# A new order of work in a sparse-attention and feed-forward kernel: weight transposes behind the first scores, a rotated steady slot

## The diff under test

No instruction's shape changes; calls change places. In `begin`, TensorE transposes the feed-forward weights behind the first pair's scores instead of ahead of them, the clock-keeping products go from 3 + 5 + 25 to 7 + 6 + 21, the product of the second sequence's values goes behind the scores, and VectorE takes the second pair's statistics behind its score products. In `slot`, the loop's seam moves: VectorE makes all score products of the next pair's first sequence before its second gate, and on TensorE the scores that followed them at the end of a slot stand at the start of the next one. The order in which value products are made and added is changed on POOL, VectorE and TensorE, and the orders in `end` likewise.

```diff
# VectorE, begin
                 score_products(first, 0, 1)
-                statistics_x(second, 0)
                 score_products(first, 0, 0, steps=2)
                 score_products(first, 1, 0)
                 score_products(first, 1, 2, steps=2)
+                statistics_x(second, 0)
                 statistics_x(second, 1)
...
# VectorE, slot
             def slot(f, b, c):
-                score_products(b, 0, 2)
-                score_products(b, 0, 0)
                 statistics_x(f, 0)
                 residual1(c, 0)
                 score_products(b, 1, 2)
+                score_products(b, 1, 1)
                 score_products(b, 1, 0)
-                score_products(b, 1, 1)
                 residual1(c, 1)
...
                 gate(c, 0)
+                statistics_u(c, 0)
+                value_products(b, 0, 0)
                 mix(c)
                 value_products(b, 0, 1)
-                value_products(b, 0, 0)
+                value_products(b, 1, 0)
                 value_products(b, 1, 1)
-                statistics_u(c, 0)
-                value_products(b, 1, 0)
+                score_products(f, 0, 1)
+                score_products(f, 0, 2)
+                score_products(f, 0, 0)
                 gate(c, 1)
                 statistics_u(c, 1)
-                score_products(f, 0, 1)
...
# ScalarE, begin
                 values(first, 0)
+                values(first, 1)
                 prepare_ffn_weights()
                 exponentials(first, 0)
-                values(first, 1)
                 exponentials(first, 1)
...
-                normalize_x1(first, 1)
-                relu_squared(first, 0)
-                scaled_x1(first)
 
             def slot(f, b, c):
+                relu_squared(c, 0)
+                normalize_x1(c, 1)
                 gate_tanh(c, 0)
                 transposed_x1(c, 1)
+                scaled_x1(c)
                 transposed_probabilities(b, 0)
+                transposed_probabilities(b, 1)
                 normalize_x(f, 0)
                 gate_tanh(c, 1)
-                relu_squared(c, 1)
-                transposed_probabilities(b, 1)
                 transposed_x(f, 0)
                 keys(f, 0)
+                relu_squared(c, 1)
...
                 exponentials(f, 1)
-                normalize_x1(b, 1)
-                relu_squared(b, 0)
-                scaled_x1(b)
...
# TensorE, begin
                 keys(first, 1)
+                copy_queries(1)
                 queries(first, 1)
-                copy_queries(1)
-                transpose_ffn_weights()
-                keep_clock(free, 3)
                 pe.wait_ge(k_ready, nth(first, 1))
                 values(first, 0)
-                keep_clock(free, 5)
                 pe.wait_ge(pool_const, 7)
+                scores(first, 0, 1, 1)
                 scores(first, 0, 2, 0)
                 scores(first, 0, 0, 3)
-                scores(first, 0, 1, 1)
+                keep_clock(free, 7)
+                scores(first, 1, 2, 3)
+                scores(first, 1, 0, 1)
+                scores(first, 1, 1, 0, final=True)
+                transpose_ffn_weights()
+                keep_clock(free, 6)
                 pe.wait_ge(v_ready, nth(first, 0))
                 values(first, 1)
-                scores(first, 1, 0, 1)
-                scores(first, 1, 2, 3)
-                scores(first, 1, 1, 0, final=True)
-                keep_clock(free, 25)
+                keep_clock(free, 21)
...
# TensorE, slot
             def slot(f, b, c):
+                scores(b, 0, 2, 2)
+                scores(b, 1, 1, 2)
+                scores(b, 1, 2, 1)
+                scores(b, 1, 0, 3, final=True)
                 pe.wait_ge(k_ready, nth(b, 1))
                 values(b, 1)
                 transpose_x1(c, 0)
                 ffn_keys(c, 0)
                 pe.wait_ge(v_ready, nth(b, 1))
                 ffn_gate(c, 0)
+                ffn_values(c, 0)
                 transpose_x1(c, 1)
-                ffn_values(c, 0)
                 transpose_probabilities(b)
                 pe.wait_ge(th_ready, nth(c, 0))
                 ffn_gate(c, 1)
+                add_from_dve(b, 0, 0, 1, opens=True)
                 pe.wait_ge(u_ready, nth(c, 0))
                 ffn_keys(c, 1)
-                add_from_pool(b, 0, 3, 1, opens=True)
-                add_from_dve(b, 0, 0, 2)
                 pe.wait_ge(th_ready, nth(c, 1))
                 transpose_x(f, 0)
-                ffn_values(c, 1)
+                add_from_dve(b, 0, 1, 2)
+                keys(f, 0)
...
-                scores(f, 0, 0, 3)
+                scores(f, 0, 1, 1)
                 project(b, 1)
-                scores(f, 0, 1, 1)
-                scores(f, 0, 2, 2)
-                scores(f, 1, 0, 2)
-                scores(f, 1, 2, 2)
-                scores(f, 1, 1, 3, final=True)
+                scores(f, 0, 0, 3)
...
# POOL, end
                 coef3(eighth, 1)
+                coef4(seventh, 1)
+                coef2(eighth, 1)
                 residual2(seventh, 0)
-                coef2(eighth, 1)
-                coef4(seventh, 1)
                 last_scale4(0)
```

More of the change, by code:

```diff
@@ L365, in begin @@
                 value_products(first, 0, 5)
+                value_products(first, 0, 2)
+                value_products(first, 0, 4)
+                value_products(first, 0, 1)
                 value_products(first, 0, 3)
-                value_products(first, 0, 1)
-                value_products(first, 0, 4)
-                value_products(first, 0, 2)
                 value_products(first, 0, 0)
-                value_products(first, 1, 5)
[L372 to L377, removed]
+                value_products(first, 1, 3)
+                value_products(first, 1, 1)
+                value_products(first, 1, 4)
+                value_products(first, 1, 0)
+                coef3(first, 0)
+                value_products(first, 1, 2)
+                value_products(first, 1, 5)
                 coef2(first, 0)
+                coef3(first, 1)
+                coef2(first, 1)
             def first_score_products(s, chunk):
@@ L437, in slot @@
             def slot(f, b, c):
-                coef3(c, 1)
-                coef2(c, 1)
                 normalize_probabilities(b, 0)
@@ L442, in slot @@
                 coef1(f)
+                value_products(b, 0, 5)
+                value_products(b, 1, 5)
+                value_products(b, 0, 0)
                 value_products(b, 0, 3)
-                value_products(b, 0, 2)
                 value_products(b, 0, 1)
-                value_products(b, 0, 0)
-                value_products(b, 0, 5)
-                value_products(b, 1, 0)
                 value_products(b, 0, 4)
                 value_products(b, 1, 3)
+                value_products(b, 0, 2)
+                coef4(c, 0)
                 value_products(b, 1, 4)
                 value_products(b, 1, 2)
-                value_products(b, 1, 5)
-                coef4(c, 0)
+                value_products(b, 1, 1)
                 coef3(b, 0)
-                value_products(b, 1, 1)
+                value_products(b, 1, 0)
                 coef4(c, 1)
@@ L459, in slot @@
                 residual2(c, 0)
+                coef3(b, 1)
+                coef2(b, 1)
                 residual2(c, 1)
             def end():
-                coef3(seventh, 1)
-                coef2(seventh, 1)
                 normalize_probabilities(eighth, 0)
@@ L468, in end @@
                 value_products(eighth, 0, 0)
+                value_products(eighth, 1, 2)
+                value_products(eighth, 1, 1)
                 value_products(eighth, 0, 1)
                 value_products(eighth, 1, 0)
-                value_products(eighth, 1, 1)
-                value_products(eighth, 1, 2)
                 coef4(seventh, 0)
@@ L552, in begin @@
                 value_products(first, 0, 0)
+                value_products(first, 1, 1)
+                score_products(second, 0, 2)
+                score_products(second, 0, 1)
                 value_products(first, 1, 0)
-                value_products(first, 1, 1)
-                score_products(second, 0, 1)
+                score_products(second, 0, 0)
             def stats(n, pair, s, src):
@@ L689, in slot @@
                 gate(c, 0)
+                statistics_u(c, 0)
+                value_products(b, 0, 0)
                 mix(c)
                 value_products(b, 0, 1)
-                value_products(b, 0, 0)
+                value_products(b, 1, 0)
                 value_products(b, 1, 1)
-                statistics_u(c, 0)
-                value_products(b, 1, 0)
+                score_products(f, 0, 1)
+                score_products(f, 0, 2)
+                score_products(f, 0, 0)
                 gate(c, 1)
                 statistics_u(c, 1)
-                score_products(f, 0, 1)
             def end():
-                score_products(eighth, 0, 2)
```

(163 more changed lines are left out.)

## The program it belongs to

```python
def fenwick_mask(T): ...          # token i sees i and i - 1, i - 2, i - 4, ..., i - 256

def attn(x, W_qkv, b_qkv, W_proj, b_proj):
    qkv = (x @ W_qkv + b_qkv).reshape(B, T, 3, H, Dh)
    ...
    attn = jnp.einsum('bhtd,bhsd->bhts', q, k) * scale
    attn = softmax(jnp.where(mask, attn, -inf))
    out = jnp.einsum('bhts,bhsd->bhtd', attn, v)
    return out.reshape(B, T, C) @ W_proj + b_proj

def ffn(x, W_r, W_k, W_v, mu_r, mu_k):
    x_prev = x shifted by one token
    xr, xk = mu_r * x + (1 - mu_r) * x_prev, mu_k * x + (1 - mu_k) * x_prev
    return sigmoid(xr @ W_r) * (square(relu(xk @ W_k)) @ W_v)

x = x + layernorm(attn(layernorm(x), ...))
x = x + layernorm(ffn(layernorm(x), ...))
```

## Where the time went without the edit

| what | value |
|---|---|
| median of 3 runs | 313.36 us (313.31 to 313.42) |
| the profiled execution's own time | 313.47 us |
| its span | 311.7 us |
| TensorE (PE) busy | 289.0 us, 93% |
| VectorE (DVE) busy | 272.1 us, 87% |
| POOL busy | 224.2 us, 72% |
| ScalarE (ACT) busy | 218.8 us, 70% |
| granted TensorE clock, mean | 0.992 of full speed |

### Profiler output for the unedited kernel

How to read it: one execution, slowest core, us unless ns; L and a number is a source line. 1 busy time by engine, 2 the same in 40 slices (tenths; PEclk the granted TensorE clock), 3 DMA queues, 4 the chain that set the end, 5 groups by cost and what they waited for, 6 DMA issues and landing times.

```text
span 311.7 us, 6646 instructions
## 1 busy us (share of the span) xinstructions
PE 289.0 (93%) x2213; PEld 225.5 (72%) x2213; DVE 272.1 (87%) x743; ACT 218.8 (70%) x610; POOL 224.2 (72%) x330
## 2 busy tenths in 40 slices
PE   7789999899998999899989999899989999999980
PEld 7456796488857795688749785789658884898770
DVE  5895999989998999989998999899998989697165
ACT  1341725986889679985898678966998578829870
POOL 5363595489966998499857997599839995484631
PEclk9999999999999999999999999999999999999996
DMA  6120030000130003100310013000110011000003
GB/s 168 72 99 1 2 135 3 0 1 2 74 130 0 4 7 130 67 0 0 135 67 0 0 67 124 11 0 0 67 67 0 0 67 67 2 0 2 2 1 135
DMA packets 7218, 13.33 MB, mean 43 GB/s; under 512 B 1312, under 2 KB 2080, under 8 KB 7200
## 3 DMA queue, kind: packets, MB, share of 16 engines
q1 hardware_dynamic: 5216, 8.85, 8.1%
q10 hardware_dynamic: 1984, 4.26, 3.7%
HBM read 4.72 MB, written 4.19 MB: 29 GB/s over the span
## 4 chain that ended last, share of the span: by engine, by line
PE 57%; ACT 29%; DVE 5%; POOL 4%; issue 2%; DMA 1%; DVEq 0%; POOLq 0%; ACTq 0%
PE at_ps L1029 21%; ACT yn L845 5%; ACT xn L854 5%; PE xk_ps L991 5%; ACT xn L767 4%; PE ff_ps L1085 4%; PE q_ps L997 4%; PE sc_ps L1022 4%; ACT un L767 3%; ACT prob L801 3%; PE at_ps L968 3%; PE xk_ps L1002 3%; POOL ln_rstd L401 3%; PE xk_ps L986 2%; PE at_ps L1054 2%; DVE x L642 2%
## 5 line engine op out<-in xcount | busy, mean ns | idle before, releaser
L241 POOL TENSOR_TENSOR pv<-probT,v_sb 128x512 f32<-128x512 f32 (+3 forms) x118 | 98.1, 873 | 6.0 <-ACT probT L805 5.8
L591 DVE SCALAR_TENSOR_TENSOR qk<-q_ps,b_col,k_sb 128x256 f32<-128x256 f32 (+6 forms) x178 | 95.0, 609 | 2.3 <-PE q_ps L997 0.8
L1029 PEld LDWEIGHTS at_ps<-ident,pv 128*128 128x128 f32 x640 | 72.5, 141 | 18.2 <-issue 14.2
L1029 PE MATMUL at_ps<-ident,pv 128*128 128x128 f32 x640 | 79.3, 273 | 0.1
L231 DVE TENSOR_TENSOR pv<-sc_ps,v_sb 128x512 f32<-128x512 f32 (+3 forms) x74 | 43.2, 647 | 0.0
L393 POOL TENSOR_TENSOR ln_rstd<-ln_var,minus_half 128x4 f32<-128x4 f32 x16 | 16.1, 1009 | 33.2 <-ACT xn L854 33.2
L1013 PE MATMUL sc_ps<-qk,head_sum 128*32 128x512 f32 (+1 forms) x384 | 37.8, 526 | 0.0
L420 POOL TENSOR_TENSOR prob<-prob,inv 128x640 f32<-128x640 f32 x16 | 20.5, 1291 | 16.1 <-DVE inv L611 16.1
L854 ACT ACTIVATE xn<-x,negm_c 128x128 f32<-128x128 f32 x64 | 24.9, 391 | 6.9 <-DVE x L642 6.9
L330 POOL TENSOR_TENSOR ln_rstd<-ln_veps,minus_half 128x4 f32<-128x4 f32 (+1 forms) x23 | 27.7, 1204 | 1.8
L845 ACT ACTIVATE yn<-at_ps,eps_share 128x128 f32<-128x128 f32 x64 | 22.6, 364 | 8.8 <-PE at_ps L1054 8.8
(11 more groups left out here) (116 smaller groups left out, 605.2 us busy)
## 6 DMA issues: line engine op xcount, KB each, us to landing
x_sb<-in_L_attn_x SPq DMA_DIRECT2D x16, 256.0 KB, 3.0
x_res<-x_sb ACTq DMA_DIRECT2D x8, 512.0 KB, 2.9
out<-o_sb SPq DMA_DIRECT2D x7, 512.0 KB, 2.8
out<-o_sb SPq DMA_DIRECT2D x2, 256.0 KB, 2.3
w_qkv<-in_L_attn_W_qkv SPq DMA_DIRECT2D x1, 192.0 KB, 4.5
w_proj<-in_L_attn_W_proj SPq DMA_DIRECT2D x1, 64.0 KB, 4.8
bp_all<-in_L_attn_b_proj ACTq DMA_DIRECT2D x1, 64.0 KB, 5.6
w_ffn<-in_L_ffn_W_r SPq DMA_DIRECT2D x1, 64.0 KB, 4.5
```

Of the source, the lines that this page charges most:

```text
L241: last = nc.gpsimd.tensor_tensor(pv[s][:, n, js:js + blocks, :].rearrange("p j (h d) -> p (j h) d", d=DH), probT[s][:, w, jt * H:(jt + blo ...
L591: last = nc.vector.scalar_tensor_tensor(qk[s][:, n, jt, pt], source[:, jt, pt], b_col[:, 0:1], k_sb[s][:, js, ps], ALU.add, ALU.mult)
L1029: done = nc.tensor.matmul(at_ps[s][:, jt, :], pv[s][:, m, js, :], ident2[:, P - a:2 * P - a], start=opens and jt == 0, stop=closes and jt ...
```

## A guess before measuring

The prediction took TensorE to bound the steady slot, busy 33.03 of 34.18 us. Gains of 1.5 (slots) + 1.7 (beginning) + 0.4 (end) = 3.6 us gave 309.8 us, range 306.3 to 313.4.

## Measured

New time over old: 1.0208, so slower.

The changed kernel took 319.84 us (319.82 to 320.00) against 313.36 us: 2.1% slower, ratio 1.0208 with a 95% interval of 1.019 to 1.0226. The profiled execution has a span of 318.3 us against 311.7 us, so the trace holds the whole difference.

The account below looks back on a forecast made before the run.

Parts of the forecast that it names:

- TensorE's 1.15 us of waiting per slot: Steady slot: the most a new order can give back, some 7 us over the six slots of the loop.
- The rival: Steady slot: TensorE waits 0.7 us more for the first direct value product, 4.2 us in six; 315.4 us; slower 0.16.
- VectorE "close behind": Steady slot: TensorE bounds, busy 33.03 of 34.18 us, with VectorE close behind at 32.21.
- The slot's gain of 0.25 us: Steady slot: TensorE's wait for the squared keys goes, six times 0.25 us, 1.5 us.
- The wait for the squared keys: Steady slot: TensorE's 0.2 us wait for keys, now placed ahead of a normalization on ScalarE, goes.
- The beginning: Ahead of the loop: first scores come earlier, part is given back on ScalarE, sum of the exponentials starts 1.7 us earlier.
- the first subtraction of the maximum: Beginning, VectorE: starts near 24.4 us, 3.2 us earlier, after scores that end near 24.2.
- the start of ScalarE's copies: Beginning: value copy and weight copies, ahead of the exponentials, can't start before about 26.2 us.
- The end: After the loop: the residual that moves behind the coefficients gives perhaps 0.4 us.

## Looking back

### Why the prediction was wrong

The prediction was 309.8 us, faster, with a range up to 313.4 us; the kernel took 319.84 us, 2.1% slower.

**The main cause is one function that takes twice as long at its new place.** The function is the mix: three VectorE instructions that blend two SBUF tiles for the second sequence's feed-forward keys. The change puts a statistic and a value product ahead of it on VectorE. So it runs among the value products of POOL (probabilities times values), where before it was done 0.4 us ahead of them. In the loop's six steady slots it went from 1.00 us to between 1.8 and 2.1 us, VectorE's busy time in one slot from 32.2 to 33.4 us, and TensorE waited 5.2 us in all for the mix, where it had not waited before. With nothing altered in the changed kernel but one operand of the mix, read from PSUM instead of SBUF, the mix was back at 0.99 us and the kernel at 313.91 us instead of 319.84: 5.9 of the 6.5 us. The same edit in the kernel before changed nothing (313.39 us both). The Trainium skill, SBUF — State Buffer, section "Who interferes with whom", says that a VectorE instruction with two SBUF inputs contends with a GpSimd instruction that reads SBUF, and that one with at most one SBUF input, outside the modes that use two ports, doesn't; the trace agrees, with 2.07 us for two SBUF inputs and 0.99 us for one.

**The step that failed: moved instructions were taken at their old durations.** The prediction said that no product is removed, so that a new order can only give back some of TensorE's 1.15 us of waiting per slot, or lose by new waits. It priced every moved call as if its length came with it. That holds for VectorE's other groups (none grew by more than 0.2 us in all), and fails for the one that reads two SBUF tiles beside a POOL that does the same: the mix took 14.6 us in the whole run instead of 8.7.

**The rival was named for the wrong reason.** The prediction's way to a slower kernel was 0.7 us of TensorE's waiting per slot for the first direct value product, 315.4 us. The trace of the changed kernel shows no such wait for that product; the wait, 1.0 us in the slot looked at, stands one step later, at the keys that need the mix. That this rival's time lay on the right side is luck.

**VectorE "close behind" was in truth part of the limit.** The prediction put TensorE alone as the bound, with VectorE at 32.21 of 34.18 us behind it. With the mix done twice at its old place, one operand from PSUM, so 0.9 us more of VectorE that don't depend on POOL, the kernel before went from 313.39 to 319.60 us: the slot grew by 0.77 us, 4.6 us over the six, and the rest came behind the last slot. VectorE's 2.0 us of idle time in a slot were no reserve, since they lie elsewhere, and TensorE waits (0.6 us) for a value product that VectorE makes behind the mix.

**The slot's gain of 0.25 us, 1.5 us in all, did not come.** The wait for the squared keys did go. But ScalarE now makes the normalization behind them, and TensorE waits 0.2 us for that; and VectorE waits 0.8 us per slot for the queries, at the head of the score products that the change set ahead of the second gate. With the mix's lengthening taken away (one operand from PSUM) the six slots were still 205.9 us against 205.1 us before: 0.8 us longer, not 1.5 us shorter. In one such slot of 34.23 us TensorE was idle for 0.92 us, 0.23 less than the 1.15 us of before, which is the gain that was forecast; but it was busy for 33.31 us instead of 33.03 with the same 258 products, and that used the gain up. Every second slot was 0.3 us longer still, with a wait of TensorE for the copy of the attention's output that those of 34.23 us don't have. Which of the moved calls does this was not separated.

**The beginning: the path right, the sizes off.** The prediction had the first subtraction of the maximum 3.2 us earlier and then 1.5 us of it given back to ScalarE, leaving 1.7 us. The first maximum came 2.5 us earlier (25.04 instead of 27.57 us), and the sum of the exponentials 0.42 us earlier (30.34 instead of 30.76). The term that was mis-sized is the start of ScalarE's copies: the prediction let them start near 26.2 us, and the first, of the second sequence's values, started at 27.72. Behind the scores TensorE still does the weight transposes, twelve clock-keeping products and the value product, from 24.91 to 27.7 us. The exponentials stand behind that copy and the weight copies; they started at 29.53 us, later than the 29.29 us of before. A reading was off too: behind VectorE's products the old kernel did the statistics of one sequence (22.67 to 23.98 us), not of two.

**The end gave nothing.** The 0.4 us for the residual that moves behind the coefficients were forecast without a row to show them, and no trace of them is left: from the last pair's transposed probabilities to the end it is 40.8 us in both kernels.

### What to carry to other kernels

When a change only moves calls, don't assume that their durations stay the same: list what each moved instruction will run beside, and see whether both engines read two tensors from SBUF. A VectorE instruction with two SBUF inputs doubled its time here beside POOL's products; one input taken from PSUM, where the same numbers still lay, removed that without moving anything. And idle time of a second engine is a reserve only if it lies between the call that grows and what another engine waits for: 0.9 us more of VectorE cost 0.77 us per slot in spite of 2.0 us of idle time.

### What the runs showed of the hardware

- The contention is not a fixed factor: it follows the length of the other engine's instructions. The mix's three instructions took 1.00 us alone, 2.07 us among POOL instructions of 256 elements (mean 0.66 us each) and 2.99 us among those of 512 (mean 1.1 us each). The Trainium skill, SBUF — State Buffer, section "SBUF: two separate sides", calls the port pair that VectorE and GpSimd share an exclusive lock that is held for the whole instruction; these three numbers agree with that.
- VectorE paid most of it. POOL's products of 256 elements had a mean of 659 ns in the changed kernel and of 632 ns with the mix's operand in PSUM, those of 512 elements 1094 and 1079 ns; all of its value products were busy for 101.8 and 100.0 us. So POOL lost 1.8 us, while the mix lost 5.9 us.
- Where the kernel before had its mix moved among the products, TensorE waited about 2.5 us for it in each slot (15.1 us in six). Two of the six slots show a mean granted clock of 0.96 and are 1.6 us longer (38.5 and 38.6 us) than the four at 1.00 (36.9 to 37.0 us); part of such a slot ran at the lower level of 1.2 GHz, in one of them right behind that wait (0.55 from 110 to 112 us). The four others had the same wait and stayed at 1.00. The kernel before showed 1.00 in all its slots.
